# Attention kernel: self and cross rows of a head stacked, score blocks of 64, a pair's heads on PSUM halves

### Which function is being tuned?

```python
y  = softmax(where(causal, q @ k.T * scale, -inf)) @ v      # per head, 256 x 256
y += softmax(qc @ kc.T * scale) @ vc                        # per head, 256 x 64
x  = x + tanh(g_xattn) * (y @ Wp + bp)
e  = argmax(softmax(_layernorm(x) @ Wr + br))
x  = x + tanh(g_ffn) * gate * (relu(ln(_layernorm(x)) @ W1[e] + b1[e]) @ W2[e] + b2[e])
```

### Which lines change?

The two operands of a head now hold self rows and cross rows under each other, in one tensor of 100 rows per head: `K` has 64 context columns and 256 key columns a head, `QQ` one column per query. Each head's matmul fills 64 partitions of PSUM, head 0 the lower and head 1 the upper half, in blocks of 64 queries (pass one) or 64 keys (pass two), and blocks that the causal mask leaves empty are not made, so that a bank holds 448 columns in place of 512. The DMA writes keys straight into `K`; `pad_keys` and `K0` are gone. The shift rows go from SBUF to SBUF with no DRAM step. Values are laid out once for all batch elements (`Vz`, `Vcz`) in the first stage; the causal mask of pass two is added by a matmul, and `select` is gone. The diff, cut:

```diff
-R = 2 * D
 NS = 2
-SHIFT = 3 * R
-QROWS, KROWS = 4 * R, 3 * R
-QRUNS = [(0, 0, 4 * R), (4 * R, 0, 2 * R), (6 * R, 0, R)]
-KRUNS = [(0, 0, 3 * R), (4 * R, R, 2 * R), (6 * R, 2 * R, R)]
+KB = T // 64
+NR = 3 * 2 * D
+SHIFT = NR
+RUNS = [(0, 0, 3), (NR + 2 * NS, 1, 2), (NR + 2 * NS + 4 * D, 2, 1)]
+ROWS = NR + 2 * NS + 6 * D
+KW = TC + T
+BW = 7 * 64
 RING = 3
-VW = 48
+VW = 32
...
-        q_scr = dram("q_scr", [B, 2, QROWS, NP * T], BF16)
-        k_scr = dram("k_scr", [B, KROWS, NP * T], BF16)
-        kc_scr = dram("kc_scr", [KROWS, NP * B * TC], BF16)
-        m_scr = dram("m_scr", [2 * B, NS, 32, P], BF16)
+        q_scr = dram("q_scr", [B, NR + 2 * NS, H, T], BF16)
+        k_scr = dram("k_scr", [B, 3 * D, H, T], BF16)
+        kc_scr = dram("kc_scr", [3 * D, H, B * TC], BF16)
...
-        K = sb("K", [P, RING, NP, 2, T], BF16)
-        K0 = sb("K0", [P, NP * T], BF16)
-        QQ = sb("QQ", [P, RING, 2, NP, T], BF16)
-        Kc = sb("Kc", [P, NP * B, 2, TC], BF16)
+        K = sb("K", [P, RING, H, KW], BF16)
+        QQ = sb("QQ", [P, RING, H, T], BF16)
         probs = sb("probs", [P, NP, 1024])
-        Vz = sb("Vz", [P, 2, 2, H // 2, VW])
-        Vcz = sb("Vcz", [P, 2, NP // 2, 32])
+        Vz = sb("Vz", [P, B, KB, NP, VW])
+        Vcz = sb("Vcz", [P, B, NP, VW])
...
             def load(b):
-                if not isinstance(b, int) or b >= 1:
-                    sp.wait_ge(s_ldq, 16 * NLD * b)
-                    sp.wait_ge(s_ldk, 16 * NLD * b)
-                if not isinstance(b, int) or b >= 1:
-                    sp.wait_ge(s_pad, 2 * b)
-                for run in KRUNS:
-                    sp.dma_start(K0[run[0]:run[0] + run[2], :],
-                                 k_scr[bass.ds(b, 1), run[1]:run[1] + run[2]].rearrange("o r t -> r (o t)")
-                                 ).then_inc(s_ldk, 16)
-                for run in QRUNS:
-                    sp.dma_start(QQ[run[0]:run[0] + run[2], bass.ds(b % RING, 1)].rearrange("r o y n t -> r (o y) (n t)"),
-                                 q_scr[bass.ds(b, 1), :, run[1]:run[1] + run[2], :]
-                                 .rearrange("o y r t -> r (o y) t")).then_inc(s_ldq, 16)
+                if b >= 1:
+                    sp.wait_ge(s_ldq, 16 * NLQ * b)
+                    sp.wait_ge(s_ldk, 16 * NLK * b)
+                for to, skip, n in RUNS:
+                    at = to
+                    for src, w in ((k_scr[b, D * skip:3 * D], slice(TC, KW)),
+                                   (kc_scr[D * skip:3 * D, :, TC * b:TC * b + TC], slice(0, TC))):
+                        sp.dma_start(K[at:at + D * n, b % RING, :, w], src).then_inc(s_ldk, 16)
+                        at += D * n
+                for to, skip, n in RUNS:
+                    if n == 3:
+                        src = q_scr[b].rearrange("r h t -> r (h t)")
+                    else:
+                        src = q_scr[b, 0:NR].rearrange("(y i d) h t -> y i d (h t)", y=2, i=3)[:, 0:n].rearrange(
+                            "y i d f -> y (i d) f")
+                    rows = 2 * D * n + (2 * NS if n == 3 else 0)
+                    sp.dma_start(QQ[to:to + rows, b % RING].rearrange("r h t -> r (h t)"), src).then_inc(s_ldq, 16)
             def shifts(hf, b, half):
                 sp.wait_ge(s_n2, hf + 1)
-                sp.dma_start(m_scr[bass.ds(hf, 1)].rearrange("o i r q -> r (o i) q"), shift[:]).then_inc(s_mw, 16)
-                sp.wait_ge(s_mw, 16 * (hf + 1))
-                sp.dma_start(QQ[SHIFT:SHIFT + 2 * NS, bass.ds(b % RING, 1), :, 4 * half:4 * half + 4, :]
-                             .rearrange("i o y n t -> i (o y) (n t)"),
-                             m_scr[bass.ds(hf, 1)].rearrange("o i (h y r) q -> (o i h) y (r q)", h=2, y=2)
-                             ).then_inc(s_mr, 16)
-                sp.wait_ge(s_mr, 16 * (hf + 1))
+                for hh in range(2):
+                    sp.dma_start(QQ[SHIFT:SHIFT + 2 * NS, b % RING, NP * hh + 4 * half:NP * hh + 4 * half + 4]
+                                 .rearrange("r h t -> r (h t)"), shift[:, 64 * hh:64 * hh + 64]).then_inc(s_mr, 16)
...
+            def clear_values(c):
+                n = 3 * c + 3 * (c > 0)
+                own = Vz[:, 2 * c:2 * c + 2]
+                pool.memset(own, 0.0).then_inc(s_vz, 1)
+                pool.wait_ge(s_vz, n + 1)
+                for hh in range(2):
+                    pool.tensor_copy(own[:, :, :, :, 16 * hh + 8].rearrange("p b k n -> p (b k n)"),
+                                     side[:, hh:hh + 1].to_broadcast([P, 2 * KB * NP])).then_inc(s_vz, 1)
...
-            def v_blocks(hf, b, half):
-                if not isinstance(hf, int) or hf >= 2:
-                    pool.wait_ge(s_pv, hf - 1)
-                pool.tensor_copy(Vz[:, half, :, :, 16:24],
-                                 v_all[:, bass.ds(2 * b, 2), 64 * half:64 * half + 64]
-                                 .rearrange("p k (h d) -> p k h d", d=D))
-            def select(b, k):
-                pool.wait_ge(s_exp, 8 * b + k + 1)
-                v = probs[:, k, :].rearrange("p (g q) -> p g q", q=256)[:, :, 0:128]
-                pool.affine_select(out=v, in_=v, compare_op=ALU.is_ge, fill=0.0, base=0,
-                                   pattern=[[0, 4], [1, P]], channel_multiplier=-1).then_inc(s_sel, 1)
...
-                act.copy(v_all[:, CT * c:CT * c + CT, :],
-                         pb(4).rearrange("p (t c) -> p t c", t=CT)).then_inc(s_v, 1)
+                act.wait_ge(s_vz, 3 * c + 3 + 3 * (c > 0))
+                for hh in range(2):
+                    own = slice(64 * hh, 64 * hh + 64)
+                    ins = act.copy(Vz[own, 2 * c:2 * c + 2, :, :, 16 * hh:16 * hh + D].rearrange("p b k n d -> p (b k) n d"),
+                                   pb(4)[own].rearrange("p (m n d) -> p m n d", n=NP, d=D))
+                ins.then_inc(s_v, 1)
...
-                act.activation(probs[:, k, :], pb(2 + 2 * (k % 2), 2), ACT.Exp).then_inc(s_exp, 1)
-            def vc_blocks(hf, b, half):
-                if not isinstance(hf, int) or hf >= 2:
-                    act.wait_ge(s_pv, hf - 1)
-                for hh in range(2):
-                    pr = slice(64 * hh, 64 * hh + 64)
-                    act.copy(
-                        Vcz[pr, half, :, 16 * hh:16 * hh + 8],
-                        vc_all[pr, bass.ds(b, 1), 64 * half:64 * half + 64]
-                        .rearrange("p o (n s d) -> p (o n) s d", s=2, d=D)[:, :, hh, :])
+                act.activation(probs[:, k, :].rearrange("p (a t) -> p a t", a=2)[:, :, 0:BW],
+                               pb(2 + 2 * (k % 2), 2).rearrange("p (a t) -> p a t", a=2)[:, :, 0:BW],
+                               ACT.Exp).then_inc(s_exp, 1)
             def shift1(hf):
                 act.wait_ge(s_mt, hf + 1)
-                if not isinstance(hf, int) or hf >= 1:
-                    act.wait_ge(s_mw, 16 * hf)
-                act.activation(shift[:, 0, :], pb(7)[0:32, 0:P], ACT.Copy, scale=-1.0).then_inc(s_n1, 1)
+                if hf >= 1:
+                    act.wait_ge(s_mr, 32 * hf)
+                act.activation(shift[0:32], pb(7)[0:32, 0:P], ACT.Copy, scale=-1.0).then_inc(s_n1, 1)
...
-            def pad_keys(b):
-                dve.wait_ge(s_ldk, 16 * NLD * (b + 1))
-                if not isinstance(b, int) or b >= RING:
-                    dve.wait_ge(s_stt, 8 * (b - RING) + 8)
-                for h in range(2):
-                    dve.tensor_scalar(K[:, bass.ds(b % RING, 1), :, h, :].rearrange("p o n t -> p (o n) t"),
-                                       K0[:].rearrange("p (n t) -> p n t", n=NP), own_rows[:, h:h + 1],
-                                       one_rows[:, h:h + 1], ALU.mult, ALU.add).then_inc(s_pad, 1)
...
-                    dve.tensor_reduce(top[:, j, 8 * i:8 * i + 8], pb(at[i]).rearrange("p (g k) -> p g k", k=64), AX_X,
+                    dve.tensor_reduce(top[:, j, 7 * i:7 * i + 7],
+                                      pb(at[i])[:, 0:BW].rearrange("p (g k) -> p g k", k=64), AX_X,
                                       ALU.max).then_inc(s_red, 1)
...
+                for u, first in ((3, 3), (2, 11), (1, 8)):
+                    dve.tensor_reduce(Mv[:, 0, :, u], top[:, :, first:first + u + 1], AX_X, ALU.max).then_inc(s_m, 1)
+                dve.tensor_copy(Mv[:, 0, :, 0], top[:, :, 1]).then_inc(s_m, 1)
+                dve.tensor_copy(Mv[:, 1, :, 0:4:3], top[:, :, 0:3:2]).then_inc(s_m, 1)
+                dve.tensor_copy(Mv[:, 1, :, 1:3], top[:, :, 7:11:3]).then_inc(s_m, 1)
+                dve.wait_ge(s_m, 6 * hf + 6)
...
-                slot = bass.ds(b % RING, 1)
-                k2 = K[:, slot, hp].rearrange("p o h t -> p (o h) t")
-                q2 = QQ[:, slot, 0, hp].rearrange("p o t -> p (o t)")
-                qc2 = QQ[:, slot, 1, hp].rearrange("p o t -> p (o t)")
-                kc2 = Kc[:, bass.ds(hp * B + b, 1)].rearrange("p o h t -> p (o h t)")
```

(191 more changed lines are left out.)

130 lines of the change are left out of this document (43 added, 87 removed).

### What does the profiler show before the change?

One profiled execution on the slowest core, in us unless ns is written; L12 is line 12 of the kernel. 1 busy time (PEld: TensorE's weight loads), 2 busy tenths in 40 slices (PEclk: granted clock), 3 DMA queues, 4 the chain that ended last, 5 costly groups with the idle time before them and its releaser, 6 DMA issues.

```text
span 308.6 us, 6535 instructions
## 1 busy us (share of the span) xinstructions
PE 224.2 (73%) x2047; PEld 158.4 (51%) x2047; DVE 233.4 (76%) x664; ACT 154.4 (50%) x275; POOL 149.9 (49%) x239
## 2 busy tenths in 40 slices
PE   0893634666698999889879888888552049999990
PEld 0461423334365655656546555655231039999980
DVE  2899998998979799899999999753536505766660
ACT  1682504102666555747547546698221028777750
POOL 5389580113524355447645565598546202444542
PEclk9999585957999999999999999999855559999996
DMA  6935699675025060611713410049700631333310
GB/s 178 138 38 153 160 178 337 151 147 158 27 68 114 18 161 6 152 28 39 171 25 94 106 39 2 7 129 335 226 34 34 172 78 54 90 105 93 85 29 10
DMA packets 26753, 32.15 MB, mean 104 GB/s; under 512 B 4657, under 2 KB 20598, under 8 KB 26625
## 3 DMA queue, kind: packets, MB, share of 16 engines
q1 hardware_dynamic: 24640, 28.05, 37.7%
q0 software_dynamic: 1504, 3.17, 3.1%
q10 hardware_dynamic: 576, 0.53, 0.7%
HBM read 20.96 MB, written 11.23 MB: 104 GB/s over the span
## 4 chain that ended last, share of the span: by engine, by line
DVE 45%; DMA 15%; PE 15%; issue 11%; SPq 6%; POOL 5%; DVEq 2%; ACT 0%; POOLq 0%; ACTq 0%
DVE top L893 16%; PE ps_all L1437 3%; DMA K<-kc_scr 3%; DMA probs<-xs_scr 3%; DVE K L799 3%; DMA xs_scr<-rcd,slot 2%; PE ps_all L1446 2%; DMA QQ<-q_scr 2%; DVE w L839 2%; POOL xs_scr L562 2%; DVE xh L822 1%; DMA xs_scr<-zrow 1%; DVE M L907 1%; DMA m_scr<-shift 1%; DVE rec L920 1%
## 5 line engine op out<-in xcount | busy, mean ns | idle before, releaser
L893 DVE TENSOR_REDUCE top<-ps_all 128x8 f32<-128x512 f32 x128 | 81.5, 681 | 8.9 <-PE ps_all L1226 8.7
L662 ACT ACTIVATE probs<-ps_all 128x1024 f32<-128x1024 f32 x64 | 65.4, 1024 | 29.3 <-PE ps_all L1252 28.9
L526 POOL TENSOR_SCALAR_AFFINE_SELECT probs<-probs 128x512 f32<-128x512 f32 x64 | 41.5, 654 | 38.7 <-ACT probs L662 38.7
L1225 PE MATMUL ps_all<-K,QQ 128*128 128x512 bf16 x64 | 26.7, 417 | 22.3 <-DVE top L893 12.8
L608 POOL DMA_INDIRECT out<-probs x23 | 22.6, 983 | 38.8 <-DVE probs L1142 37.2
L1127 DVE TENSOR_TENSOR probs<-ps_all,cols 128x512 f32<-128x512 f32 x23 | 15.9, 692 | 22.5 <-PE ps_all L1437 21.0
L1250 PE MATMUL ps_all<-QQ,K 128*128 128x256 bf16 x128 | 28.6, 277 | 4.1 <-DMA QQ<-m_scr 3.8
L492 POOL TENSOR_TENSOR w<-w 128x512 bf16<-128x512 f32 x12 | 16.6, 1385 | 29.6 <-DVE w L839 29.5
L1437 PE MATMUL ps_all<-probs,K 128*128 128x128 f32 x184 | 26.2, 289 | 0.0
L1251 PE MATMUL ps_all<-QQ,K 128*128 128x128 bf16 x128 | 25.0, 222 | 0.0
L1446 PE MATMUL ps_all<-w,probs 128*128 x184 | 24.2, 276 | 0.2 <-ACT probs L768 0.2
(11 more groups left out here) (189 smaller groups left out, 561.6 us busy)
## 6 DMA issues: line engine op xcount, KB each, us to landing
QQ<-q_scr SPq DMA_DIRECT2D x8, 512.0 KB, 5.1
q_scr<-w SPq DMA_DIRECT2D x16, 192.0 KB, 3.2
probs<-xs_scr SPq DMA_DIRECT2D x23, 129.0 KB, 2.0
QQ<-q_scr SPq DMA_DIRECT2D x8, 256.0 KB, 6.0
w<-in_w SPq DMA_DIRECT2D x1, 2048.0 KB, 9.4
k_scr<-w SPq DMA_DIRECT2D x8, 192.0 KB, 3.3
K<-k_scr SPq DMA_DIRECT2D x8, 192.0 KB, 2.9
x_sb<-in_x SPq DMA_DIRECT2D x4, 256.0 KB, 4.1
```

The costliest lines, as they stand in the source:

```text
L526: pool.affine_select(out=v, in_=v, compare_op=ALU.is_ge, fill=0.0, base=0, pattern=[[0, 4], [1, P]], channel_multiplier=-1).then_inc(s_sel, 1)
L662: act.activation(probs[:, k, :], pb(2 + 2 * (k % 2), 2), ACT.Exp).then_inc(s_exp, 1)
L893: dve.tensor_reduce(top[:, j, 8 * i:8 * i + 8], pb(at[i]).rearrange("p (g k) -> p g k", k=64), AX_X, ALU.max).then_inc(s_red, 1)
L1225: pe.matmul(b0, q2[:, P:T], k2, start=True, stop=True)
```

### How long did it take before?

| | before |
|---|---|
| median of 3 runs | 312.76 us |
| profiled execution, own time | 310.41 us |
| span of that execution | 308.6 us |
| busy PE / PEld / DVE / ACT / POOL | 224.2 / 158.4 / 233.4 / 154.4 / 149.9 us |
| chain that ended last, by engine | DVE 45%, DMA 15%, PE 15%, issue 11%, SPq 6%, POOL 5% |
| one body, 117.9 to 137.9 us (20.0 us): PE / DVE / ACT / POOL busy | 17.49 / 17.89 / 11.82 / 9.38 us |
| one body, 158 to 178 us (20.0 us): PE / DVE / ACT / POOL busy | 17.66 / 19.69 / 11.83 / 11.37 us |
| granted TensorE clock in these bodies, of full speed | 1.00 |

### Did it help?

The edit cost 15.7% of the run time.

| | before | after |
|---|---|---|
| median | 312.99 us (4 runs, 311.10 to 314.51) | 361.56 us (4 runs, 360.27 to 364.45) |
| ratio, 95% interval | | 1.157 (1.147 to 1.166) |
| span of the profiled execution | 308.6 us | 358.4 us |
| first exponential of pass two, from the start | 72.8 us | 91.5 us |
| first to last exponential | 142.8 us | 174.8 us |

The kernel became 49 us slower. Of the 49.8 us between the two spans, 18.8 lie before pass two begins and 32.0 in the attention stage; the experts gained 1.0.

The account below looks back on a forecast made before the run. The prediction took VectorE as the bound, with TensorE close behind. Savings of 15 us in the bodies, 4 us before them and 4 us from the shifts' DRAM step sum to 23 us, giving 290 us, range 272 to 310.

Parts of the forecast that it names:

- VectorE as the bound of a body, with TensorE close behind: Attention stage: of a 20.0 us body, VectorE is busy 17.9 to 19.7 us and sets the time, TensorE 17.5.
- VectorE falls by 2.8 us a body, to 15 to 17: Attention body: key copies (1.65 us) and an eighth of each reduction (1.36) go, masking gives 0.5, longer maxima add 0.7.
- The halves run side by side, and TensorE ends at 16.5 to 17.5 us: Attention matmuls: two heads on PSUM halves overlap, but weight loads of 26 instructions replacing 11 eat most of the gain.
- A body of 17.8 us, 2.2 less, seven times over: Attention stage: each body becomes about 17.8 us, some 2.2 us less, seven times, for 15 us saved.
- The strongest way to the other side, halves that don't overlap, 330 us: Attention stage: without overlap TensorE takes some 7 us more a body, 24 us bodies; chance of slower 0.12.
- shorter ahead of pass two with the padding gone (4 us less): Before the attention bodies: context-key load shortens, its 2.61 us padding goes, GpSimd clears more; net 4 us saved.
- the shifts without their DRAM step (4 us less): Near 87 us: the shifts' DRAM step, which holds the queue of loads, goes; 4 us saved.
- the load inside a body at nothing: Attention bodies: the forecast's sum has no term for the loads made inside a body.
- The experts stay: Experts: no change in time, so no term in the sum.

### Why was the prediction wrong?

I predicted 290 us, 272 to 310, with a chance of 0.12 of slower; the kernel took 361.56 us against 312.99. The main cause is the shape of two DMAs. The stacked query layout loads 32 and 16 rows with a source whose outer dimension is 2, and such a DMA ran on about 2 of the 16 DMA engines (DMA share 0.12 to 0.14, 49 to 57 GB/s), while the query loads before ran at 0.94 to 0.98. With only these two loads cut into one DMA for each outer index, same bytes to the same places, the kernel took 329.02 us, 32.5 less. With such loads put into the kernel before, and nothing else of the change, it took 343.15 us, 31.7 more.

- **VectorE as the bound of a body, with TensorE close behind.** True of the kernel before (17.9 to 19.7 and 17.5 of 20.0 us busy). Of the work that the change leaves, TensorE has slightly more (16.8 to 17.3 us a body, VectorE 14.9 to 16.4). Neither was true of the kernel that came out: its body waited for a load.
- **VectorE falls by 2.8 us a body, to 15 to 17.** About right. A reduction went from 679 to 618 ns, where an eighth less would be 594; the key copies are gone; VectorE was busy 15.8 us a body on average in three undisturbed bodies.
- **The halves run side by side, and TensorE ends at 16.5 to 17.5 us.** Right: a pass two of 2304 columns took 0.53 us, and TensorE was busy 16.8 to 17.3 us in those bodies.
- **A body of 17.8 us, 2.2 less, seven times over.** The 17.8 is right as far as the engines go: with the load cut and a fourth slot for a batch element's keys and queries (three before), the third to sixth bodies took 17.7 to 17.8 us. As built they took 25.5 to 26.7. The seven is not: counted from first exponential to first exponential, only these four bodies took 18.6 to 20.6 us before the change, the first two 16.8 and 17.8. In the four, the kernel with a fourth slot gained 8.6 us in all, where the sum had 15.
- **The strongest way to the other side, halves that don't overlap, 330 us.** It did not happen. The time did end on the other side, by another way and further out.
- **The loads: shorter ahead of pass two with the padding gone (4 us less), the shifts without their DRAM step (4 us less), and the load inside a body at nothing.** This is the step that failed. I took the loads from the rows of before and counted bytes and engines' work, and did not ask what shape each new DMA has. The last query DMA landed 10.7 us after its issue began in each body (11.0 ahead of pass two), where before it was about 6; each long body waited for it. The shift load, direct now, landed 9.5 us after its own, because it was issued right behind such a load; with the cut it still took 6.4. Pass two began at 91.5 us in place of 72.8, where I had it some 4 us earlier than before.
- **The load's place on the path.** Even with the cut the load is too long for its slot. Its issues went from 6, some 3 us on SP, to 9, some 6 us (11 with the cut), it can start only when a slot comes free, and pass one asks for it half a body later. A faster body makes that half shorter: with the cut alone, bodies still took 20.3 to 23.4 us. A fourth slot brought the kernel to 317.75 us, or leaving out three context-key loads an element, from the fourth on, to 317.13. So I had an engine made faster and left what feeds it as it was.
- **The experts stay.** Right: 93.0 and 92.0 us from the last exponential to the end.

Added up by the ratios to the kernel before in the same set of runs: of 15.7 per cent, 10.2 go with the two-engine loads (1.157 to 1.055), 4.3 with the load's length (1.055 to 1.012 with a fourth slot), and 1.2 are left (0.2 to 2.2). Where these lie can be read only roughly, from one of that kernel's longer executions, with a span 9.0 us over the one before. There pass two begins 12.6 us later, less a gain of 1.3 in the attention stage, where the two slow first bodies take back 8.5 us of what the others win, and 2.2 after it. So the late start is what is left. With the load cut alone it was 9.8 us; leaving out the context-key loads ahead of pass two gave back 3.5 of them. The rest lies, by SP's timeline, in the loads of the second and third element, which start later and take longer to issue and to land; no run took it out.

### What carries over to other kernels?

When a change lays data out anew, look at the outermost dimension of each DMA on both sides, not only at its bytes and run lengths: here an outermost dimension of 2 on the source put 32 and 16 rows on two engines. In the trace such a load showed as a long stretch at a share of about 2/16 with every engine idle. And when a body gets shorter, ask at once whether the loads that are issued half a body ahead still fit into that half.

### What did the runs show of the hardware?

- About two DMA engines (share 0.12 to 0.16) moved 45 to 57 GB/s together, in two kernels and with runs of 4 and of 8 KB; a packet of 8 KB took 0.31 us. A small load issued behind such a load, 8 KB of shift rows, landed after 9.5 us.
- A DMA of strided rows (the key loads) cost SP mostly 0.6 to 0.8 us of issue, one of contiguous 8 KB rows (the query loads) mostly 0.3 to 0.6.
- The standstills cost twice: the granted clock fell to 0.5 of full speed, 1.2 GHz, in the wait, and four pass one matmuls that start at 148.69 us, right after it, took 0.58 us where the same four took 0.36 at 140.36. Over whole bodies it was 0.80 to 0.85 after the change, and 1.00 in three bodies with the load cut and a fourth slot.
- The 16-element comparison on VectorE fell from 735 to 168 ns in the kernel after, but stood at 510 in the kernel with four slots, where GpSimd masks nothing either; what slows it was not tried.
